# Lists by one-hot products, results in place, and an MoE stage's gate and up as three rounded products

### Which function is being tuned?

```
x = x + tanh(g_xattn[0]) * xattn0(layernorm(x), ctx, ...)   # top-2 of 64 context rows
x = x + tanh(g_ffn[0])   * moe0(layernorm(x), ...)          # 32 experts, top 6, 192 slots each
x = x + tanh(g_xattn[1]) * mha(layernorm(x), ctx, ctx)      # 16 heads, 64 keys
x = x + tanh(g_ffn[1])   * moe1(layernorm(x), ...)          # 8 experts, top 2, and a shared expert

def moe1(x, ...):                                            # T = 2048 rows, H = 512, I = 352
    probs = softmax(x @ router_w.T)
    topk_w, topk_idx = top_k(probs, 2); topk_w = topk_w / sum(topk_w)
    for each expert e:
        out = silu(x @ gate_w[e]) * (x @ up_w[e]) @ down_w[e]
        acc = acc + combine[:, e] * out                      # combine: topk_w at topk_idx, else 0
    return acc + silu(x @ s_gate_w + s_gate_b) * (x @ s_up_w + s_up_b) @ s_down_w + s_down_b
```

### What does the change do?

Stage 4's gate and up. ACT rounds each quarter of a tile's expert weights (128 x 704) to WH1 and DVE subtracts it from the weights to WL1, a ring of 5 quarters; ACT also rounds the transposed rows straight from PSUM (XH1) and DVE writes the rest (XL1). `up1(n, q)` is then 12 rounded matmuls of 352 columns for each half. `up1` comes in two halves with turn(n+1) between. ACT and DVE load the tile's weight offset into a register of their own, and PE loads it before `down1`. YS1 goes from three buffers to two, SL1 from two to one.

```
-            def up1(n):
...
-                for q in range(2):
-                    for k in range(4):
-                        r = e.matmul(PB[2 + 2 * (n % 2) + q][:, 0:I1], XT1[n % 2][:, k, :], W1[:, bass.ds(r0 + (q * 4 + k) * I1, I1)], start=(k == 0), stop=(k == 3))
...
+            def up1(n, q):
+                if q == 0:
+                    w.wait_ge(V, V["xl1", n])
+                    w.wait_ge(V, V["in1", n - 2] if n > 1 else V["end3"])
...
+                for h in range(2):
+                    u = (4 * n + 2 * q + h) % 5
+                    w.wait_ge(V, V["wl1", n, 2 * q + h])
+                    for k in range(2):
+                        kk = 2 * h + k
+                        e.matmul(ps, xh[:, kk, :], WL1[u][:, k, :], start=(kk == 0), stop=False)
+                        e.matmul(ps, xh[:, kk, :], WH1[u][:, k, :], start=False, stop=False)
+                        r = e.matmul(ps, xl[:, kk, :], WH1[u][:, k, :], start=False, stop=(kk == 3))
...
+            def split1(n, p, r0):          # ACT
+                m = 4 * n + p - 5
+                w.wait_ge(P, P["up1", m // 4, m % 4] if m >= 0 else P["end3"])
+                copy(WH1[(4 * n + p) % 5]..., W1[:, bass.ds(r0 + 2 * I1 * p, 2 * I1)], "wh1", n, p)
...
+            def split1(n, p, r0):          # DVE
+                w.wait_ge(A, A["wh1", n, p])
+                tt_(flat[0], W1[:, bass.ds(r0 + 2 * I1 * p, 2 * I1)], flat[1], ALU.subtract, "wl1", n, p)
```

```
+            def ls1(b, i):
+                w.wait_ge(V, V["oh", b, i])
+                w.wait_ge(V, V["rd", b])
+                lo, hv, hw = OH1[i]
+                for p in range(4):
+                    e.matmul(Q[0][:, 128:256], hv[:, p // 2, p % 2, :], lo[:, p // 2, p % 2, :], start=(i == 0 and p == 0), stop=(i == 1 and p == 3))
+                for p in range(4):
+                    r = e.matmul(Q[1][:, 128:256], hw[:, p // 2, p % 2, :], lo[:, p // 2, p % 2, :], start=(i == 0 and p == 0), stop=(i == 1 and p == 3))
...
-            for b in range(4):
-                w.wait_ge(V, V["adr1", b])
...
-                        e.indirect_dma_start(LIST1, bass.IndirectOffsetOnAxis(ap=adi[:, j, k:k + 1], axis=0), rec[:, j, k, :], None).then_inc(l_sc1.sem, l_sc1.tell("list", b))
```

```
             def y1(b, j):
                 w.wait_ge(P, P["d1", b, j])
-                if b or j > 1:
-                    w.wait_ge(l_ac1[j % 2], l_ac1[j % 2]["out", b, j - 2] if j > 1 else l_ac1[j % 2]["out", b - 1, j + 2])
-                stt(AC1[j % 2], PB[j][:, :], TG[:, 3:4], xr[b][:, j, :], ALU.mult, ALU.add, "y1", b, j)
+                w.wait_ge(A, A["xn1", b, j])
+                x = xr[b][:, j, :]
+                stt(x, PB[j][:, :], TG[:, 3:4], x, ALU.mult, ALU.add, "y1", b, j)
```

The tables. All of `ORDER` is new for stage 3, and for stage 1 up to `lg.0`. One line of PE's table for the end of batch 0 shows the kind of change:

```
-... ug.0.4 uu.0.4 lg1.0 ug.0.5 lgT1.0 pT.0 d1.0.0 cnt1.0 d1.0.1 d1.0.2 d1.0.3 hT1.1.0 hT1.1.1 ov.0 hT1.1.2 fc.1 ...
+uu.0.2 lg1.0 ug.0.3 uu.0.3 lgT1.0 ug.0.4 uu.0.4 cnt1.0 ug.0.5 pT.0 ov.0 ls1.0.0 ls1.0.1 d1.0.0 d1.0.1 d1.0.2 hT1.1.0 d1.0.3 hT1.1.1 ...
```

More of the change, by code:

```diff
@@ L302, in program @@
         SS1 = [late(D) for _ in range(2)]
-        AC1 = [late(D) for _ in range(2)]
+        G1 = [late(512) for _ in range(2)]
+        late(512)
+        OH1 = [tuple(S(o + 512 * i, 2, K1, 128) for i in range(3)) for o in (15872, late.at[0] - 1536)]
         SB1, CC1 = late(12), late(4, 5 * E1)
-        LB1 = late(256, p1=NT)
+        LT = late(2, 128)
         SMX, SSM, PRM, PRS = late(16), late(16), late(4), late(4)
@@ L991, in scaled, with expert1 @@
+            def expert1(n):
+                w.wait_ge(l_w1[min(n, 7)], l_w1[min(n, 7)]["we"])
+                w.wait_ge(V, V["etk"])
+                return e.value_load(ETK[0:1, n:n + 1], min_val=0, max_val=7 * WE1)
             def scaled(n):
                 w.wait_ge(P, P["down1", n])
-                if n > 2:
-                    w.wait_ge(l_fin, l_fin["add", n - 3])
-                copy(YS1[n % 3], PB[6 + n % 2][:, :], "ys1", n, scale=WSL[:, n:n + 1])
+                if n > 1:
+                    w.wait_ge(l_fin, l_fin["add", n - 2])
+                else:
+                    for j in range(2):
+                        w.wait_ge(l_ac1[j], l_ac1[j]["out", 3, 2 + j])
+                copy(YS1[n % 2], PB[6 + n % 2][:, :], "ys1", n, scale=WSL[:, n:n + 1])
@@ L997, in scalar @@
+            w.wait_ge(V, V["end3"])
+            r0 = expert1(0)
+            for p in range(4):
+                split1(0, p, r0)
             turned1(0)
             for n in range(NT):
-                w.wait_ge(P, P["up1", n])
-                w.wait_ge(V, V["in1", n - 2] if n > 1 else V["end3"])
+                if n + 1 < NT:
+                    r0 = expert1(n + 1)
+                    split1(n + 1, 0, r0)
+                    turned1(n + 1)
+                    split1(n + 1, 1, r0)
+                w.wait_ge(P, P["up1", n, 1])
+                w.wait_ge(V, V["in1", n - 1] if n else V["end3"])
@@ L1001, in scalar @@
                 table(SILU)
                 own()
-                e.activation(SL1[n % 2], PB[2 + 2 * (n % 2)][:, 0:I1], ACT.Silu).then_inc(A.sem, A.tell("sl1", n))
+                e.activation(SL1, PB[2 + 2 * (n % 2)][:, 0:I1], ACT.Silu).then_inc(A.sem, A.tell("sl1", n))
                 if n + 1 < NT:
-                    turned1(n + 1)
+                    split1(n + 1, 2, r0)
                 if n:
                     scaled(n - 1)
+                if n + 1 < NT:
+                    split1(n + 1, 3, r0)
@@ L1706, in outs @@
                 w.wait_ge(V, V["y1", b, j])
-                e.dma_start(OUT[i * 128:(i + 1) * 128, :], AC1[j % 2]).then_inc(l_ac1[j % 2].sem, l_ac1[j % 2].tell("out", b, j))
+                e.dma_start(OUT[i * 128:(i + 1) * 128, :], xr[b][:, j, :]).then_inc(l_ac1[j % 2].sem, l_ac1[j % 2].tell("out", b, j))
             steps = {"rows": rows, "hn2": hn2, "out": outs}
```

281 lines of the change are left out of this document (160 added, 121 removed).

### What does the profiler show before the change?

The page is one execution under the profiler, slowest core; times in us unless marked ns, Lnnn a source line. Parts: engine busy times, 40 slices in busy tenths (PEclk is TensorE's granted clock), DMA queues, the critical chain, the costliest instruction groups (busy, mean ns, idle before and its releaser), DMA issues.

```text
span 1228.1 us, 12898 instructions
## 1 busy us (share of the span) xinstructions
PE 1092.1 (89%) x4616; PEld 766.3 (62%) x4616; DVE 460.9 (38%) x1052; ACT 324.8 (26%) x525; POOL 321.6 (26%) x251
## 2 busy tenths in 40 slices
PE   7979998899999999867958979868679999999996
PEld 7648545698889898625627557455246555665563
DVE  3577675344345544254322544615101111111111
ACT  2334231233344433113103143221011222212221
POOL 0001121255556655300020110202013323333232
PEclk9975889899999999976978979978889999999998
DMA  9611030799999998542070040127923333332330
GB/s 320 259 52 52 3 107 35 260 272 285 337 272 276 275 283 208 99 154 91 9 101 28 1 69 1 42 28 260 323 85 56 60 61 63 67 56 58 65 69 8
DMA packets 56878, 158.16 MB, mean 129 GB/s; under 512 B 11843, under 2 KB 12227, under 8 KB 51536
## 3 DMA queue, kind: packets, MB, share of 16 engines
q1 hardware_dynamic: 32000, 90.11, 23.4%
q0 software_dynamic: 21056, 44.66, 18.4%
q10 hardware_dynamic: 3760, 22.57, 5.6%
HBM read 116.11 MB, written 45.80 MB: 132 GB/s over the span
## 4 chain that ended last, share of the span: by engine, by line
PE 73%; DVE 12%; DMA 8%; ACT 3%; issue 2%; POOL 1%; SPq 0%; ACTq 0%; POOLq 0%; DVEq 0%
PE pb L653 15%; PE pb L514 13%; PE pb L670 8%; PE pb L360 6%; PE pb L361 6%; PE pb L362 6%; PE pb L355 5%; DVE f L1019 3%; DMA out<-f 3%; PE pb L478 3%; DVE f L1027 2%; PE pb L443 2%; PE pb L430 2%; DMA f<-hn_rows,f 2%; PE pb L491 2%
## 5 line engine op out<-in xcount | busy, mean ns | idle before, releaser
L653 PE MATMUL pb<-experts,f 128*128 x624 | 193.0, 463 | 2.1 <-ACT f L700 1.6
L514 PE MATMUL pb<-f,f 128*128 128x192 f32 x1024 | 177.8, 327 | 2.1 <-DVE f L1031 2.1
L514 PEld LDWEIGHTS pb<-f,f 128*128 128x128 f32 x1024 | 167.3, 190 | 5.9 <-issue 2.6
L1019 DVE TENSOR_TENSOR f<-f,pb 128x352 f32<-128x352 f32 (+6 forms) x102 | 47.6, 466 | 321.1 <-ACT f L1003 189.8
L355 PE MATMUL pb<-f,f 128*128 128x128 f32 (+1 forms) x620 | 94.5, 295 | 73.1 <-DVE r L1019 18.2
L653 PEld LDWEIGHTS pb<-experts,f 128*128 128x128 f32 x624 | 116.5, 192 | 61.2 <-issue 4.0
L355 PEld LDWEIGHTS pb<-f,f 128*128 128x128 f32 (+1 forms) x620 | 78.4, 159 | 97.0 <-ACT f L924 36.6
L360 PE MATMUL pb<-r,r 128*128 128x512 f32 (+2 forms) x320 | 134.7, 421 | 3.4 <-DVE r L1019 3.3
L1027 DVE SCALAR_TENSOR_TENSOR f<-pb,f,f 128x512 f32<-128x512 f32 (+2 forms) x92 | 61.6, 670 | 181.4 <-PE pb L362 87.1
L361 PE MATMUL pb<-r,r 128*128 128x512 f32 (+2 forms) x320 | 128.7, 402 | 0.0
L362 PE MATMUL pb<-r,r 128*128 128x512 f32 (+2 forms) x320 | 128.3, 401 | 0.0
(11 more groups left out here) (124 smaller groups left out, 1112.8 us busy)
## 6 DMA issues: line engine op xcount, KB each, us to landing
f<-in_we SPq DMA_DIRECT2D x32, 1024.0 KB, 8.4
experts<-in_we ACTq DMA_DIRECT2D x8, 2176.0 KB, 17.8
f<-in_we SPq DMA_DIRECT2D x32, 512.0 KB, 6.2
hn_rows<-f SPq DMA_DIRECT2D x32, 256.0 KB, 2.0
f<-acc_rows SPq DMA_DIRECT2D x32, 256.0 KB, 5.1
acc_rows<-f SPq DMA_DIRECT2D x24, 256.0 KB, 2.4
out<-f SPq DMA_DIRECT2D x16, 256.0 KB, 7.8
f<-in_x SPq DMA_DIRECT2D x3, 1024.0 KB, 19.2
```

What stands on the lines that cost most here:

```text
L514: r = e.matmul(ps[:, m * CAP:(m + 1) * CAP], WR[x % 4][:, base + k * 256 + m * 128:base + k * 256 + (m + 1) * 128], XT[x % 2][:, k, :], st ...
L653: r = e.matmul(PB[2 + 2 * (n % 2) + q][:, 0:I1], XT1[n % 2][:, k, :], W1[:, bass.ds(r0 + (q * 4 + k) * I1, I1)], start=(k == 0), stop=(k = ...
L1019: e.tensor_tensor(dst, x, y, op).then_inc(V.sem, V.tell(*name))
```

### What were the times without the change?

| | us |
|---|---|
| median of three runs | 1230.57 |
| the profiled execution | 1229.93 |
| its span | 1228.1 |
| PE busy (share of the span) | 1092.1 (89%) |
| DVE busy | 460.9 (38%) |
| ACT busy | 324.8 (26%) |
| POOL busy | 321.6 (26%) |
| stage 1, 2, 3, 4 (by the first instructions of each) | 232, 278, 387, 331 |

### What was predicted before the run?

PE was taken as the bound, by its columns in stage 4 and its waits between stage 3's batches; 1229.93 less 32 (stage 4), 25 (stage 3) and 5 (stage 1) gave 1168 us, range 1150 to 1204.

### Did it help?

The kernel now needs 3.1% less time.

The changed kernel took 1189.83 us in the median of four runs (1185.15 to 1191.82), the kernel before 1230.3 in its four; the ratio is 0.9686 with a 95% interval of 0.9642 to 0.973. The forecast was 1168, with a range of 1150 to 1204. Of the 62 us forecast, 40 came, and in the profiled execution (1185.15, the fastest of the four) 44.8 us of the span. The stage on which most was staked gave what was forecast, and most of what is missing is missing in stage 3.

The account below looks back on a forecast made before the run.

Parts of the forecast that it names:

- Stage 4: Gate and up with 24 rounded products for 8 fp32 ones: PE's tile from 8.09 to 7.23 us, -32 us.
- rival A: Stage 4 keeps its pace: products at the weight loads' 0.2 us, or an uncovered register load; 1200 us, chance 0.14.
- The thin margin: Stage 4: the splits' loop through ACT and DVE takes some 6.8 us against PE's 7.23, a margin of 0.4.
- Rival B: Stage 4: the splits' loop sets the period, DVE standing still for POOL's transfers; +50 us, chance 0.06.
- The gaps: PE's idle stretches after stage 3's batches fall from 25.5, 16.6 and 15.6 us to 5.4, 5.9 and 6.1.
- Batch 2: Stage 3: shorter gap less lists, with one-hots behind the gates and lists between d1's parts, -5.9 us.
- Rival C: Stage 3 gives nothing: one-hots, lists and value products ahead of d1 stall PE, the tail grows; 1193 us, chance 0.13.
- Batches 0 and 1: Stage 3: shorter gaps less lists and waits for one-hots, -11.4 us in batch 0 and -2.4 in batch 1.
- Stage 1: A new order up to the router moves DVE's statistics and maxima into earlier idle time, -5 us.
- Batch 3 and the tail: Stage 3's end: the route moves behind the last product, -8.9 us to d1; the tail to stage 4 grows 3.3.

Follow-up runs that it names:

- e1: The changed kernel with stage 4's gate and up put back to 8 fp32 products a tile, no splits: 0.9887 of the kernel before, span 1221.9 us.
- e5: The changed kernel without the third product of stage 4's gate and up, 16 products a tile instead of 24: 0.9495 of the kernel before.
- e2: The kernel before with results written in place and no wait for their store, lists still on POOL: 0.9975 of the kernel before.
- e3: The changed kernel with each result waiting again for the store of the result two before it: 0.961 of the kernel before.
- e9: The kernel before with all of POOL's list writes held back until after the last batch, buffers and waits kept: 1.0161 of the kernel before.
- e4: The changed kernel with batch 2's last shared-expert product moved ahead of the places, and d1's second part ahead of the lists: 0.9621 of the kernel before.
- e7: The changed kernel with e4's order, stage 1's old tables, three expert loads behind batch 3's rows, the last four on SP after two gathers: 1177.28 us.

### Why was the prediction right, and where it was wrong?

- **Stage 4: right in mechanism and size.** -32 forecast, -33.8 in the profiles, 35.7 by e1. Products 0.160 apart (0.162), the tile 7.19 (7.23), so the weight loads' recorded 0.19 us don't set the pace: rival A is refuted. The thin margin was real, 0.4 forecast and 0.44 by e5, but that the sizes agree is luck: the prediction found its 6.8 in a loop over ACT and DVE and put DVE's own list at 5.48 to 6.5, while by e5 that list takes 6.71, since 1.2 us go into pauses between its instructions, for which the sum had no term of its own.
- **Rival B: refuted.** The period is 7.19, and the subtraction takes 893 ns with POOL at work in every tile. The Trainium skill's rule of exclusion, "SBUF — State Buffer", section "SBUF: two separate sides", is not seen on DVE's side; POOL's gather, 0.18 us longer, is the only row that could be its trace, and it costs nothing here.
- **The gaps: right in size by luck, wrong in cause.** "`y1` writes in place and waits for no store" was to take the gaps to 5.4, 5.9 and 6.1; they are 6.45, 7.25 and 5.84. But e2 has the write in place and the old gaps, e3 the wait and the new gaps, e9 the old buffers and most of the gain. Of POOL's writes the prediction says "what they held up was the old tail"; they were what held up the gaps as well. The size came out because the lists left POOL in the same change: with the write in place alone it would have been missed by some 40 us. I had read in the chain which transfer ended last, and not asked why 256 KB took 20 us, nor looked at ACT's wait beside it.
- **Batch 2: wrong, the step that cost most.** "In batch 2 they lie behind the gates": the one-hots do, but the route, the scores and the maxima moved ahead of the last product on DVE, and d1 waited 8.8 us, for which the sum had no term. The batch came to +4.9 for -5.9. For batch 3 the same question had been asked of the old order; here it was not asked of the new one. e4 moved it and got 3.4 back. Rival C comes nearest to this, a new step ahead of d1 that stalls PE, but it named the one-hots, lists and value products, and three batches in place of one.
- **Batches 0 and 1: mis-sized.** The lists take 0.22 us a product as taken (a row of four: `863.00 0.89 PE pb L637 x8`); but from the first gate to d1 are 10.2 and 9.8 us more than before, where 8.7 and 8.3 were forecast, and the gaps are 1 us longer.
- **Stage 1: wrong.** -5 forecast, nothing found. The transposes of batch 2's weights came 3.2 us earlier in this pair of profiles (79.53 for 82.76), but with the old tables that start lies between 72.66 and 83.04, so this can't be told. What every profile shows is that PE, with other transposes now between, takes 14.3 us from there to the router in place of 11.8; the router began 0.7 us earlier, and stage 2 1.4 us later.
- **Batch 3 and the tail: right** to 1.2 us.

The median, 1189.83, lies outside the forecast's own 1152 to 1182 and nearest to rival C's 1193, but not for C's reason. The misses add up: 10.8 in batch 2, 5.7 in batches 0 and 1, 4.2 ahead of them, less 3.2 elsewhere, 17.5 of the 62.

### What carries over to other kernels?

When a chain of waits leads through a transfer, ask what makes that transfer slow before giving it more buffers: here tiny scattered writes of another queue did, and a look at the queues beside it would have told. A new order has to be walked by the wait that ends last in each engine's list, above all what now stands ahead of the one instruction that the bounding engine needs. Three rounded products in place of each fp32 one took 3.84 us here for 4.74, because other engines could make the halves within the time that was left; in that reckoning an engine's list has to be walked with the pauses between its instructions, and not by its busy share.

### What did the runs show of the hardware?

- Rounded products of 352 columns start 0.160 us apart at the full clock, 0.013 above 352 columns at 2.4 GHz, with a weight load for each, whose record lasts 0.190 us.
- 8 indirect writes of 128 x 8 bytes a batch took stores of 256 KB from 2 to 20 us, though their own packets took 0.9% of the DMA engines' time.
- DVE's subtractions, products and copies of stage 4 follow each other with pauses of 0.1 to 0.21 us, 1.2 of 6.71 us a tile in e5.
- The register load, bounded by 0.99, shows once in the chain of e7, on ACT:

```profile
872.85 0.47 ACTq L1017
```

- A gather of 128 rows that took 8.24 us under a stream of expert weights took 3.5 without it.
